# Layer 0 edge sort in four column groups: 64 and 104 columns instead of 72 and 96

### Which function is being tuned?

```python
support = jnp.concatenate([AC, AD_plus_BC], axis=1)          # 3125 x 256
vals = support[edge_col] * edge_w[:, None]                   # 50000 x 256
output = jax.ops.segment_sum(vals, edge_row, num_segments=N)
...
normed = (output - mean) * jax.lax.rsqrt(var + BN_EPS) * bn_weight + bn_bias
return jnp.tanh(normed)
```

### Which lines change?

The sizes of the first two column groups become 64 and 104. All else follows from them: the groups' blocks are 88, 128, 136 and 136 instead of 96, 120, 136 and 136, still 488; the first group has 8 batches instead of 9, the second 13 instead of 12. By `plan()` the second group's batches begin in slot 19 as before and the last begins in slot 66 instead of 74; the third group's ranking begins in slot 76 instead of 84, and its 14 batches are spread from slot 95 instead of 103 to slot 194. The slots of the attention and the MLP (from 100 on) stay.

```diff
@@ -18,7 +18,7 @@
 E = 50000
 PB = 8
 EB = 8
-GCOLS = [72, 96, 112, 112]
+GCOLS = [64, 104, 112, 112]
 ECOLS = sum(GCOLS)
 RING = 12
 PICK = 5
```

### What does the profiler show before the change?

The page is one execution under the profiler, slowest core; times in us unless marked ns, Lnnn a source line. Parts: engine busy times, 40 slices in busy tenths (PEclk is TensorE's granted clock), DMA queues, the critical chain, the costliest instruction groups (busy, mean ns, idle before and its releaser), DMA issues. The chain is left out here.

```text
span 1822.6 us, 29436 instructions
## 1 busy us (share of the span) xinstructions
PE 1545.3 (85%) x8775; PEld 1310.4 (72%) x8776; DVE 1036.0 (57%) x2319; ACT 827.6 (45%) x2498; POOL 740.1 (41%) x857
## 2 busy tenths in 40 slices
PE   4879689976898898767399999999939979994997
PEld 3747557755776687446399999999926669994886
DVE  6888776668888555656722232233258676624332
ACT  3339467763777676850032332232214436671110
POOL 1377756664666677720123333333200073001443
PEclk9959889996999999975599999999969989996999
DMA  4133623252335733332611111111056334233552
GB/s 150 48 95 108 98 68 87 85 77 71 93 93 177 190 107 105 104 35 67 223 32 32 36 36 32 36 34 36 25 173 188 106 90 124 104 117 119 173 182 90
DMA packets 98806, 175.28 MB, mean 96 GB/s; under 512 B 26417, under 2 KB 67946, under 8 KB 98444
## 3 DMA queue, kind: packets, MB, share of 16 engines
q0 software_dynamic: 37040, 105.62, 22.4%
q1 hardware_dynamic: 60422, 67.12, 11.3%
q10 hardware_dynamic: 1238, 1.23, 0.2%
HBM read 137.82 MB, written 38.01 MB: 96 GB/s over the span
## 5 line engine op out<-in xcount | busy, mean ns | idle before, releaser
L503 POOL DMA_INDIRECT g_rows<-support,g_idx x488 | 467.9, 959 | 241.4 <-issue 124.8
L975 PE MATMUL banks<-g_rows,g_hot 128*128 128x256 f32 x976 | 295.7, 420 | 92.4 <-DVE g_acc L731 49.4
L975 PEld LDWEIGHTS banks<-g_rows,g_hot 128*128 128x128 f32 x976 | 182.1, 206 | 161.8 <-issue 112.0
L731 DVE TENSOR_TENSOR g_acc<-g_acc,banks 128x256 f32 x488 | 204.6, 419 | 138.1 <-PE banks L975 86.6
L1294 ACT ACTIVATE ex_hs<-banks,ex_b 128x128 f32<-128x128 f32 x456 | 124.2, 384 | 319.3 <-PE banks L1218 319.3
L1218 PEld LDWEIGHTS banks<-ex_xt,ex_w 128*128 128x128 f32 x1824 | 214.5, 193 | 4.7 <-DVE ex_xt L1307 0.9
L1218 PE MATMUL banks<-ex_xt,ex_w 128*128 128x128 f32 x1824 | 215.0, 277 | 1.2 <-DVE ex_xt L1307 1.2
L1358 PE MATMUL banks<-ffn_w,ex_hs 128*128 x912 | 206.1, 379 | 0.0
L545 ACT ACTIVATE g_hot<-g_hot,g_recw 128x128 f32<-128x128 f32 x488 | 158.7, 391 | 86.0 <-DVE g_hot L725 85.9
L1358 PEld LDWEIGHTS banks<-ffn_w,ex_hs 128*128 128x128 f32 x912 | 168.9, 190 | 20.7
L931 PE MATMUL banks<-ffn_w 128*128 128x272 f32 (+1 forms) x640 | 160.7, 395 | 18.7 <-ACT ffn_w L555 18.5
(11 more groups left out here) (397 smaller groups left out, 2578.1 us busy)
## 6 DMA issues: line engine op xcount, KB each, us to landing
ffn_w<-in_f_w SPq DMA_DIRECT2D x16, 1024.0 KB, 11.8
hidden<-ar_ht SPq DMA_DIRECT2D x25, 512.0 KB, 3.0
f_wd<-in_f_wd SPq DMA_DIRECT2D x8, 1024.0 KB, 7.8
g_rows<-support,g_idx POOLq DMA_INDIRECT x488, 2.8
cp_y<-results SPq DMA_DIRECT2D x10, 512.0 KB, 7.6
graph<-cp_gr SPq DMA_DIRECT2D x25, 130.0 KB, 3.3
support<-g_td SPq DMA_DIRECT2D x25, 128.0 KB, 1.7
normed<-rt_xs SPq DMA_DIRECT2D x25, 128.0 KB, 1.7
```

The costliest lines, as they stand in the source:

```text
L503: pool.indirect_dma_start(out=rows[j % RING][:, :], out_offset=None, in_=d.support, in_offset=bass.IndirectOffsetOnAxis(ap=idx[:, j:j + 1] ...
L731: dve.tensor_tensor(a, a, out_bank[j % 6].unsqueeze(1), ALU.add).then_inc(s_add, 1)
L975: pe.matmul(out_bank[j % 6], hot[j // EB % 3][:, j % EB, :], rows[j % RING][:, :], start=True, stop=True).then_inc(s_sum, 1)
```

### How long did it take before?

| | before |
|---|---|
| median of 3 runs | 1822.16 us (1817.81 to 1822.17) |
| the profiled execution, own time | 1824.47 us |
| its span | 1822.6 us |
| mean granted clock | 0.914 |
| PE busy over the span | 1545.3 us (85%) |
| DVE / ACT / POOL busy | 1036.0 / 827.6 / 740.1 us |
| first and last gather issued | 85.2 and 786.4 us |

### What was predicted before the run?

TensorE's placing was taken to bound the stretch before the first gather, and the second group's ranking and a full ScalarE the loop. The terms -3.8 + 1.5 + 4.6 = +2.3 us gave 1824.5 us, between 1815 and 1834.

### Faster or slower?

Change in run time: +0.4%.

| | before | after |
|---|---|---|
| median of 7 runs | 1822.16 us (1817.81 to 1825.69) | 1829.35 us (1824.12 to 1833.78) |
| span of the profiled execution | 1822.6 us | 1826.4 us |
| last gather issued | 786.36 us | 792.89 us |
| from the last gather to the end | 1036.2 us | 1033.5 us |

The kernel became slower by 7.2 us, a ratio of 1.004 with a 95% interval of 1.0023 to 1.0057. The two profiled executions are 6.5 us apart when the last gather is issued, and the unchanged rest of the program takes 2.7 us less in the one after. In six profiled executions of this study, all with the same code there, that rest took between 1031.6 and 1036.2 us, so I don't put those 2.7 us down to the change. Most of the argument therefore goes by the gathers, counted from 0, so that the last is number 487.

A forecast was written before the change was run, and what follows sets the result against it.

The forecast's parts named there:

- The earlier start: Ahead of the first gather, where TensorE's placing matmuls bound: one batch less and narrower rows start the gathers about 3.8 us earlier.
- The longer ranking: In the loop, the second group's ranking on VectorE grows by a twelfth over five wide steps: 1.5 us more.
- ScalarE paces the batches: Second group's batches, four slots apart: 20 ScalarE instructions take 5.7 us against 5.0 us of gathers, so ScalarE sets the pace.
- The price of the squeezed batches: Second group's batches in the loop: the ninth batch's weighing, 16 instructions, passes from GpSimd to ScalarE, counted as 4.6 us.
- I count neither gain nor loss there: Third group's ranking stretch: it starts eight slots earlier, the total of slots stays 488, counted as worth nothing.
- The way to the other side: Row-buffer ring makes up ScalarE's lag, thinner third group lightens TensorE by 2.7 us or more: 1817 us or somewhat below.
- The clock: On the bad side, a gap on TensorE lowers its clock again, as in the ranking stretch (0.74): could bring 1833 us.

### Why was the prediction right about the range and too low in the cost of the loop?

The forecast was 1824.5 us, within 1815 to 1834, with no change beyond 0.3% as the likeliest case (0.45) and slower by more at 0.30. The measured time is 1829.35 us, 7.2 us or 0.4% slower: inside a range of 19 us, but beyond the 0.3%, and three times the 2.3 us that the sum gave. So the time was met by the width of the range, and the sum was not.

The main cause of the outcome is ScalarE in the stretch where the second group is sorted, eight columns a batch. Moving eight columns from the first group to the second moves a batch's weighing, 16 instructions, from GpSimd to ScalarE, and leaves 88 gathers instead of 96 to hide thirteen batches instead of twelve behind. The batches then stand on four passes of the loop instead of five, which hold 5.0 us of gathers and 5.8 us of ScalarE's work. Between 140 and 190 us ScalarE was busy for 50.00 us of 50 (49.11 before), and the gathers fell from 40 to 34. With seven eighths of that group's edge weighing left out of ScalarE, the kernels with and without the change took 1816.27 and 1815.86 us: 0.4 us apart instead of 7.2.

Two more pairs of numbers place the loss. A slot is one pass of the loop, with one gather; gathers are counted from 0, and the last is number 487. Gather 88 goes out 7.59 us later than before the change, and the last one 6.53 us later, so all of it arises while the second group is sorted. From the first gather to the last, the loop takes 11.3 us more than before (712.52 and 701.19 us). With the weighing left out of both kernels it is 5.3 us more (700.85 and 695.53 us), which leaves 6.0 us to ScalarE. The forecast counted 6.1 us for the loop in all.

- **The earlier start.** Forecast: the placing matmuls bound the stretch ahead of the first gather, and one batch less with narrower rows gives 3.8 us. Measured: 4.8 us (85.17 to 80.37). The gapless run of placing matmuls shrank from 17.06 us (65.96 to 83.02) to 13.29, which is the 3.8 us as forecast, and it began 1.0 us earlier. The term left out is that the first group's own ranking on VectorE gets narrower too: from its last wide steps to the first batch took 8.70 us before and 7.74 after. The start also scatters: the first gather went out between 84.28 and 85.45 us in the three kernels with 72 columns in the first group, and between 79.58 and 80.37 in the three with 64.
- **The longer ranking.** Forecast 1.5 us. From the first gather to the first batch of the second group took 34.90 us before and 36.75 after, 1.85 us more.
- **ScalarE paces the batches.** Forecast: 20 ScalarE instructions on four slots, 5.7 us, above the 5.0 us of four gathers. The batches came 5.82 us apart, and the timeline showed every fourth gather waiting an extra 0.85 us. The mechanism was right. By the Trainium skill's figures for ScalarE ("ScalarE: Activation LUTs", section "What ACT_TABLE_LOAD costs": 186 ns plus 0.833 ns an element, 93 ns for each pointer operand, 93 ns of overlap back to back) an instruction of 128 columns with a pointer scale is estimated at 386 ns, and 293 ns from one to the next. The trace agrees: 392 ns mean of one, 50.00 us / 173 = 289 ns from one to the next.
- **The price of the squeezed batches.** This is the step that failed, in its size. The sum took 4.6 us, ScalarE's own time for the batch that it takes over. But once ScalarE sets the pace, every batch costs the difference of pace, not only the added one: 0.7 us by the forecast's own 5.7 and 5.0 us, which over the twelve gaps between thirteen batches is an estimated 8.4 us. The forecast worked out that pace and didn't put it into the sum. Measured, gathers 40 to 88 took 60.00 us before and 70.09 after. ScalarE's share of what the loop lost is the 6.0 us: leaving out the weighing shortens the loop by 11.7 us with the change and by 5.7 us without it, since ScalarE had a backlog before, too. And TensorE, which has wider blocks to place, was counted at nothing: with the weighing left out it had no idle time between 140 and 190 us, its batches came 5.14 us apart, and gathers 40 to 88 took 61.98 us instead of 59.99, 2.0 us more. Together the squeezed batches cost some 8.0 us where 4.6 were counted.
- **"I count neither gain nor loss there".** The prediction said that the third group's ranking starts eight slots earlier, that the total of slots stays the same, and that this is worth nothing. The ranking began at the same time as before (203.53 and 203.87 us) with eight gathers more still to come, and those cost next to nothing beyond what they took before: at the same gather, the lag was 7.59 us at number 88 and 7.85 at number 204. With the third group's schedule put back to its old slots, the ranking began 6.8 us later, the last gather went out 1.9 us earlier, and the time was 1826.03 us against some 1827.2 us by estimate. With the weighing left out of both kernels, the change cost 1.7 us behind gather 88. So this step was short by some 2 us, which is the smaller part of the miss.
- **The way to the other side.** It was said that the ring of 12 buffers would let ScalarE's lag be made up in its idle stretch, and that the thinner third group would lighten TensorE. The lag is not made up: the kernel with the change lies behind the same kernel with seven eighths of the weighing left out by 12.03 us at gather 88 and by 12.46 us at the last one. In ScalarE's idle stretch VectorE is the busiest engine (43.16 us of 50 between 200 and 250 us). Whether the thinner third group gives anything back isn't shown: against the kernel before, the lag shrinks from 12.7 us at gather 96 to 7.9 at the third group's unpack, but part of the 12.7 is only the earlier ranking.
- **The clock.** Between 200 and 250 us TensorE's granted clock, a mix of its two levels of 1.2 and 2.4 GHz, was 0.71 before and 0.64 after, in a stretch where it was busy for 29.66 and 26.23 us of 50. I can't price that from these runs alone. It isn't needed for the 7 us: between 140 and 200 us the granted clock was 1.00 in both kernels, and gather 84, issued at 202.63 us instead of 195.04, was 7.59 us late already.

The terms measured add up: -4.8 us for the start and +11.3 us for the loop are the 6.5 us by which the last gather is late. Of the 11.3, some 1.8 are the longer ranking, 2.0 TensorE's placing, 1.7 what lies behind gather 88, and 6.0 ScalarE (11.3 to within 0.2 us). Each is a difference between single profiled executions, so it is good to some tenths of a microsecond at best.

What stays open: how much of ScalarE's part comes from the shorter first group, which squeezes the batches, and how much from the thirteenth batch. With the second group alone enlarged, at the third's expense, the kernel was 0.21% slower (0.07% to 0.35%), and from the first gather to gather 88 it took 6.2 us more than before, where the change took 12.4. So about half of the loss in that stretch comes with the larger second group, its longer ranking included, and the other half with the shorter first.

### What carries over to other kernels?

In a software-pipelined loop where the sort of one group hides behind the work of the group before, shrinking the first group shortens the prologue but also the cover of the next sort. Add up, for each engine, the work that must fit behind that cover: here ScalarE was 98% busy there before the change (49.11 us of 50), so the 4.8 us won in the prologue were spent before the next stage began. Once an engine becomes the pace, price the change by the difference of pace over all iterations of the stretch (0.7 us by twelve gaps here), not by the engine's time for the one piece of work that was added (4.6 us). And when a change moves a stage to another loop slot, don't compare the times at which the stage begins; compare the time of the same iteration in both kernels, here gather 88, 7.59 us late.

### What did the runs show that I had not expected?

ScalarE at 49.11 us busy in 50 was already a limit before the change, although the gathers kept their 1.25 us: without seven eighths of the group's edge weighing the unchanged kernel was 4.0 us faster. Part of that showed only between gathers 96 and 104, where the lead over the kernel with the full weighing grew from 2.2 to 5.4 us. GpSimd issues its gathers ahead of TensorE through the ring, so an unbroken row of gathers in one window doesn't prove that the engines behind it have room.
